# A new order of the start in a fused attention kernel on eight cores

**Profiler page.** One profiled execution on the slowest core, in us unless ns is written; L12 is line 12 of the kernel. 1 busy time (PEld: TensorE's weight loads), 2 busy tenths in 40 slices (PEclk: granted clock), 3 DMA queues, 4 the chain that ended last, 5 costly groups with the idle time before them and its releaser, 6 DMA issues.

```text
span 394.2 us, 8319 instructions; the slowest of 8 cores (391.2 to 394.2 us)
## 1 busy us (share of the span) xinstructions
PE 381.0 (97%) x2943; PEld 360.5 (91%) x2943; DVE 290.6 (74%) x554; ACT 247.1 (63%) x364; POOL 150.8 (38%) x126
## 2 busy tenths in 40 slices
PE   6899999999999999999999999999999999999992
PEld 5689899999999999999999999999999999999992
DVE  2676876859688695968869596886958688695845
ACT  4587776584858657484865748486575847656311
POOL 1244235170623517062361705336170532615141
PEclk9799999999999999999999999999999999999998
DMA  6100001002003030200303011030301103010112
GB/s 184 41 3 0 2 2 53 2 2 91 17 0 109 2 106 2 76 32 2 108 0 108 2 62 47 0 109 2 106 2 53 55 2 109 0 55 2 54 55 106
DMA packets 5367, 17.41 MB, mean 44 GB/s; under 512 B 848, under 2 KB 976, under 8 KB 5328
## 3 DMA queue, kind: packets, MB, share of 16 engines
q1 hardware_dynamic: 5184, 16.64, 12.2%
q10 hardware_dynamic: 144, 0.26, 0.2%
HBM read 8.51 MB, written 8.39 MB: 43 GB/s over the span
## 4 chain that ended last, share of the span: by engine, by line
PE 94%; DVE 2%; DMA 1%; issue 1%; ACT 1%; DVEq 0%; SPq 0%; POOLq 0%; ACTq 0%
PE att_ps L706 58%; PE score_ps L680 15%; PE turn_ps L695 4%; PE turn_ps L696 4%; PE turn_ps L697 4%; PE turn_ps L755 3%; PE turn_ps L649 2%; PE turn_ps L650 2%; PE turn_ps L648 2%; DMA x_sb<-x 1%; PE score_ps L669 1%; DVE neg_max L436 0%; DVE last_stats L529 0%; ACT probs L347 0%; DVE y_sb L514 0%
## 5 line engine op out<-in xcount | busy, mean ns | idle before, releaser
L706 PEld LDWEIGHTS att_ps<-values,probs 128*128 128x128 f32 x2048 | 245.5, 191 | 9.3
L706 PE MATMUL att_ps<-values,probs 128*128 128x129 f32 x2048 | 246.4, 275 | 0.0
L347 ACT ACTIVATE probs<-score_ps,neg_max 128x1024 f32<-128x1024 f32 x128 | 142.8, 1116 | 76.7 <-DVE neg_max L436 76.7
L436 DVE TENSOR_REDUCE neg_max<-score_ps 128x1 f32<-128x1024 f32 x128 | 154.9, 1220 | 23.6 <-PE score_ps L680 23.1
L680 PE MATMUL score_ps<-qb,qa 96*128 96x512 f32 x256 | 84.5, 420 | 0.9 <-ACT probs L347 0.4
L257 POOL TENSOR_TENSOR values<-vt,values 128x512 f32<-128x512 f32 (+1 forms) x30 | 25.0, 833 | 130.0 <-DVE values L465 130.0
L241 POOL TENSOR_TENSOR vt<-vt,value_bias 128x512 f32<-128x512 f32 x32 | 40.9, 1280 | 78.7 <-ACT vt L337 78.7
L680 PEld LDWEIGHTS score_ps<-qb,qa 96*128 96x128 f32 x256 | 40.4, 192 | 3.2 <-issue 1.6
L337 ACT COPY vt<-turn_ps 128x1024 f32<-128x1024 f32 x32 | 32.4, 1011 | 16.7 <-PE turn_ps L697 16.7
L490 DVE SCALAR_TENSOR_TENSOR pre<-att_ps,col_inv,vt 128x128 f32<-128x128 f32 x128 | 37.6, 346 | 6.3 <-DVE col_inv L484 2.8
L695 PE MATMUL turn_ps<-w_hi,x_hi 128*128 128x256 f32 x128 | 38.2, 298 | 1.7 <-DVE w_lo L449 1.5
(11 more groups left out here) (69 smaller groups left out, 258.1 us busy)
## 6 DMA issues: line engine op xcount, KB each, us to landing
x_sb<-x SPq DMA_DIRECT2D x15, 512.0 KB, 5.2
out<-y_sb SPq DMA_DIRECT2D x15, 512.0 KB, 2.9
x_sb<-x SPq DMA_DIRECT2D x2, 256.0 KB, 3.8
out<-y_sb SPq DMA_DIRECT2D x1, 256.0 KB, 2.1
out<-y_sb ACTq DMA_DIRECT2D x1, 256.0 KB, 2.3
adj_sb<-adj SPq DMA_DIRECT2D x1, 64.0 KB, 4.6
wq_sb<-wq_rep SPq DMA_DIRECT2D x1, 48.0 KB, 2.8
vec<-vectors SPq DMA_DIRECT2D x1, 3.0 KB, 4.7
```

Source lines behind the costliest of these rows:

```text
L347: act.activation(probs[:, p, k, :], score_ps[:, k % 2, :], ACT.Exp, bias=neg_max[:, p, k:k + 1], accum_out=row_sum[:, p, k:k + 1]).then_in ...
L436: dve.tensor_reduce(neg_max[:, b % 2, k:k + 1], score_ps[:, k % 2, :], AX.X, ALU.max, negate=True).then_inc(max_done, 1)
L706: done = pe.matmul(att_ps[:, (b * NO + g) % 2, at:at + VW], probs[:, b % 2, i, j * P:(j + 1) * P], values[:, b % 2, i, :], start=(i == 0 a ...
```

**Old kernel.**

- time, median of 3 runs: 395.12 us (394.37 to 395.79)
- span of the profiled execution, slowest core: 394.2 us
- spans of the eight cores: 391.2 to 394.2 us
- PE busy: 381.0 us (97%)
- DVE busy: 290.6 us (74%)
- ACT busy: 247.1 us (63%)
- POOL busy: 150.8 us (38%)
- chain that ended last, PE's share: 94%

**Computes.**

```python
x_q = jnp.einsum('dc,bcn->bnd', wq, x)          # 32 query channels, also the keys
x_k = jnp.einsum('dc,bcn->bdn', wq, x)
attn = softmax(jnp.einsum('bnd,bdm->bnm', x_q, x_k), axis=-1)
attn = attn / (EPS + attn.sum(axis=1, keepdims=True))
x_v = jnp.einsum('dc,bcn->bdn', adj, x) + bv[None, :, None]
x_r = jnp.einsum('bdn,bnm->bdm', x_v, attn)
t = jnp.einsum('dc,bcn->bdn', adj, x - x_r) + bt[None, :, None]
t = batchnorm(t, bn_mean, bn_var, gamma, beta)
out = layernorm(x + (x + relu(t)))
```

**Patch.** The small loads (`wq`, `vectors`, `adj`) are issued by ScalarE's queue, and maps 1 to 3 are requested only once map 0 has landed. The first projection is a plain fp32 product of the loaded map and `wq_sb`, into `att_ps`; the constants from `adj` go to `turn_ps`. GpSimd makes the low part of map 0. VectorE adds the bias of map 0's values while it reads them from PSUM, and ScalarE copies the other half of each block. The split of `wq` is moved behind the first scores. In the start slots, the second set of values moves from slot 3 to 2, attention of map 0 from slots 4, 6, 6, 7 to 3, 4, 5, 6, the projection of map 1 from slot 5 to 4. The dummy products change from 7 and 6 to 5, 2 and 3.

```diff
-        WARM = (7, 6)
+        WARM = (5, 2, 3)
@@ sync
             sp.dma_start(x_sb[:, 0, HALVES[0]], x[0][:, HALVES[0]]).then_inc(first_half_loaded, 16)
-            sp.dma_start(wq_sb[:, :], wq_rep).then_inc(wq_loaded, 16)
             sp.dma_start(x_sb[:, 0, HALVES[1]], x[0][:, HALVES[1]]).then_inc(x_loaded[0], 16)
-            sp.dma_start(vec[:, :], vectors).then_inc(vec_loaded, 16)
-            sp.dma_start(adj_sb[:, :], adj).then_inc(adj_loaded, 16)
+            sp.wait_ge(x_loaded[0], 16)
             for b in range(1, XSLOTS):
                 sp.dma_start(x_sb[:, b, :], x[b]).then_inc(x_loaded[b], 16)
@@ gpsimd
+            split_first_x(0)
+            split_first_x(1)
             split_x(1)
-            add_bias(0, 0)
             for k in range(NB):
                 scale_first_values(k)
-                if k == 1:
-                    add_bias(0, 1)
@@ scalar
+            def round_first_q(t, half):
+                act.wait_ge(q_done, half + 1)
+                act.copy(t[:, 0, HALVES[half]], att_ps[0:REP, half, :]).then_inc(q_rounded, 1)
+            def copy_first_adj(half):
+                act.wait_ge(vt_biased, half + 1)
+                act.copy(vt[:, 0, half * 4:half * 4 + 4, C:2 * C],
+                         turn_ps[:, :].rearrange("p (n w) -> p n w", n=4)[:, :, C:2 * C]).then_inc(vt_copied, 1)
...
+            act.dma_start(wq_sb[:, :], wq_rep).then_inc(wq_loaded, 16)
+            act.dma_start(vec[:, :], vectors).then_inc(vec_loaded, 16)
+            act.dma_start(adj_sb[:, :], adj).then_inc(adj_loaded, 16)
...
             round_x(0, 0)
+            for half in range(2):
+                round_first_q(qa, half)
+                round_first_q(qb, half)
+            act.wait_ge(const_mm, 1)
+            act.activation(adj_sT_neg[:, :], turn_ps[:, 0:C], ACT.Copy, scale=-1.0).then_inc(neg_copied, 1)
+            act.copy(w_hi[:, C:2 * C], turn_ps[:, 0:C]).then_inc(w_hi_done, 1)
+            act.wait_ge(const_mm, 3)
+            act.copy(w_hi[:, 0:C], turn_ps[:, BANK:BANK + C]).then_inc(w_hi_done, 1)
+            act.copy(value_bias[:, :], turn_ps[:, BANK + C:BANK + 2 * C]).then_inc(w_hi_done, 1)
+            round_x(0, 1)
             act.wait_ge(wq_loaded, 16)
             act.copy(wq_hi[:, :], wq_sb[:, :]).then_inc(wq_hi_done, 1)
...
             round_x(1)
             for t in range(START_SLOTS):
                 exponent(t // NB, t % NB)
-                if t == 1:
-                    copy_vt(0, 0)
-                if t == 3:
-                    copy_vt(0, 1)
+                if t == 0:
+                    copy_first_adj(0)
+                if t == 2:
+                    copy_first_adj(1)
@@ vector
+            def bias_first_values(half):
+                dve.wait_ge(vt_done, half + 1)
+                dve.tensor_tensor(vt[:, 0, 4 * half:4 * half + 4, 0:C],
+                                  turn_ps[:, :].rearrange("p (n w) -> p n w", n=4)[:, :, 0:C],
+                                  value_bias[:, None, :].broadcast_to([P, 4, C]), ALU.add).then_inc(vt_biased, 1)
...
+            split_first_q(0, 0)
+            split_first_q(1, 0)
+            split_first_q(1, 1)
+            adj_low_parts()
             for t in range(START_SLOTS):
                 row_max(t // NB, t % NB)
                 if t == 0:
-                    product_low_part()
+                    split_first_q(0, 1)
+                    bias_first_values(0)
+                    first_recip(0)
                 if t == 1:
-                    first_recip(0)
+                    dve.wait_ge(wq_hi_done, 1)
+                    dve.tensor_tensor(wq_lo[:, :], wq_sb[:, :], wq_hi[:, :].bitcast(F32),
+                                      ALU.subtract).then_inc(wq_lo_done, 1)
                 if t == 2:
                     first_recip(1)
-                if t == 5:
+                    bias_first_values(1)
+                if t == 4:
                     first_recip(2)
                     norm_shift()
@@ tensor
+                pe.wait_ge(wq_loaded, 16)
                 for h, cols in enumerate(HALVES):
...
+                    pe.matmul(att_ps[0:REP, h, :], wq_sb[:, :], x_sb[:, 0, cols], start=True,
+                              stop=True).then_inc(q_done, 1)
...
             for t in range(START_SLOTS):
                 scores(t // NB, t % NB)
                 if t == 1:
                     values_and_adj(0, 0)
+                if t == 2:
+                    values_and_adj(0, 1)
                 if t == 3:
-                    values_and_adj(0, 1)
+                    attend_first(0)
                 if t == 4:
-                    attend_first(0)
+                    attend_first(1)
+                    project(1)
                 if t == 5:
-                    project(1)
+                    attend_first(2)
                 if t == 6:
-                    attend_first(1)
-                    attend_first(2)
+                    attend_first(3)
                 if t == 7:
-                    attend_first(3)
                     values_and_adj(1, 0)
...
                 if t == 13:
                     project(2)
+                    attend_first_rest(0)
                 if t == 14:
-                    attend_first_rest(0)
                     attend_first_rest(1)
                     attend_first_rest(2)
```

More of the change, by code:

```diff
@@ L229, in _, with split_first_x @@
             pool.tensor_tensor(bn_inv[:, :], bn_veps[:, :], minus_half[:, :], ALU.pow).then_inc(bn_chain, 1)
+            def split_first_x(half):
+                cols = HALVES[half]
+                pool.wait_ge(x_hi_done, half + 1)
+                pool.tensor_tensor(x_lo[:, 0, cols], x_sb[:, 0, cols], x_hi[:, 0, cols].bitcast(F32),
+                                   ALU.subtract).then_inc(first_x_lo_done, 1)
             def split_x(b):
@@ L322, in round_x @@
                 act.copy(x_hi[:, b % 2, cols], x_sb[:, b % XSLOTS, cols]).then_inc(x_hi_done, inc)
+            def round_first_q(t, half):
+                act.wait_ge(q_done, half + 1)
+                act.copy(t[:, 0, HALVES[half]], att_ps[0:REP, half, :]).then_inc(q_rounded, 1)
             def round_q(b):
[L326 to L330, removed]
+                act.wait_ge(q_done, 2 * b + 2)
+                act.copy(qa[:, b % 2, :], turn_ps[0:REP, :]).then_inc(q_rounded, 2)
+                act.copy(qb[:, b % 2, :], turn_ps[0:REP, :]).then_inc(q_rounded, 2)
+            def copy_first_adj(half):
+                act.wait_ge(vt_biased, half + 1)
+                act.copy(vt[:, 0, half * 4:half * 4 + 4, C:2 * C],
+                         turn_ps[:, :].rearrange("p (n w) -> p n w", n=4)[:, :, C:2 * C]).then_inc(vt_copied, 1)
             def copy_vt(b, half):
@@ L368, in _ @@
             round_x(0, 0)
+            for half in range(2):
[8 more added lines that the diff above has]
+            round_x(0, 1)
             act.wait_ge(wq_loaded, 16)
             act.copy(wq_hi[:, :], wq_sb[:, :]).then_inc(wq_hi_done, 1)
[L371 to L374, removed]
             round_x(1)
-            act.wait_ge(const_mm, 3)
-            act.copy(w_hi[:, 0:C], att_ps[:, 1, 0:C]).then_inc(w_hi_done, 1)
-            act.copy(value_bias[:, :], att_ps[:, 1, C:2 * C]).then_inc(w_hi_done, 1)
             for t in range(START_SLOTS):
                 exponent(t // NB, t % NB)
-                if t == 1:
-                    copy_vt(0, 0)
-                if t == 3:
-                    copy_vt(0, 1)
+                if t == 0:
+                    copy_first_adj(0)
+                if t == 2:
+                    copy_first_adj(1)
                 if t == 4:
@@ L416, in _, with split_first_q, split_q @@
         def _(dve):
-            def split_first_x(half):
+            def split_first_q(part, half):
+                t, r = ((qa, 2 * D), (qb, D))[part]
                 cols = HALVES[half]
[L420 to L424, removed]
+                dve.wait_ge(q_rounded, 2 * half + 2)
+                dve.tensor_tensor(t[r:r + D, 0, cols], att_ps[r:r + D, half, :],
+                                  t[r:r + D, 0, cols].bitcast(F32), ALU.subtract).then_inc(q_split, 1)
+            def split_q(b, part):
                 t, r = ((qa, 2 * D), (qb, D))[part]
[L427 to L432, removed]
+                dve.wait_ge(q_rounded, 4 * b + 4)
+                dve.tensor_tensor(t[r:r + D, b % 2, :], turn_ps[r:r + D, :],
+                                  t[r:r + D, b % 2, :].bitcast(F32), ALU.subtract).then_inc(q_split, 2)
             def row_max(b, k):
@@ L437, in row_max, with adj_low_parts @@
                                   negate=True).then_inc(max_done, 1)
-            def adj_parts():
+            def adj_low_parts():
                 dve.wait_ge(w_hi_done, 1)
-                dve.tensor_scalar(adj_sT_neg[:, :], att_ps[:, 0, 0:C], -1.0, None, ALU.mult).then_inc(neg_copied, 1)
-                dve.tensor_tensor(w_lo[:, C:2 * C], att_ps[:, 0, 0:C], w_hi[:, C:2 * C].bitcast(F32),
```

(51 more changed lines are left out.)

**Forecast.** The prediction took TensorE to bound the kernel from about 30 us on, after a start chained through loads, ScalarE and VectorE. Values of map 1 4.0 us sooner: 395.1 less 4.0 gives 391.1 us, range 389.4 to 393.6 us.

**Effect.** New time over old: 1.0044, so close to no change.

| | kernel before | changed kernel |
|---|---|---|
| time, median of 10 runs each | 395.33 us | 396.73 us (396.22 to 397.96) |
| ratio to before | | 1.0044, 95% interval 1.003 to 1.0057 |
| span of the profiled execution, slowest core | 394.2 us | 394.8 us |
| PE busy | 381.0 us | 380.9 us |

The change made the kernel slower by 0.44%. Against the forecast of 391.1 us it is 5.6 us off, and on the other side of before.

What follows compares the result with a forecast made beforehand.

Steps and rivals of the forecast that it cites:

- attention starts ahead of the projection of map 1 and fills TensorE: Start slots: third maximum near 14.5 us instead of 18.95 us; attention ahead of the projection of map 1 fills TensorE.
- The projection in fp32: First projection: 512 columns take about 0.9 us; both halves end near 6 us, a little later at a low clock.
- a low clock in the new gaps: Start: this, or the load of map 1 held back, could take 1 to 2 us of the gain.
- The first scores: Start: first scores near 8.5 us instead of 12.05 us, 3.6 us sooner.
- The loads: Map 0: first half there at 3.82 us; second half, without 1.5 MB of other loads ahead, at about 4.5 us.
- The forecast's own terms: First scores: projection ends near 6 us, four half-map copies of about 0.62 us, last low part of 0.7 us.
- The base: Times of the kernel before that the gain was counted from: values of map 1 at 30.81 us, total 395.1 us.
- The forecast moment for the values of map 1: End of the start: values of map 1 near 26.8 us instead of 30.81 us, 4.0 us sooner.
- the step from the low parts at 24 us to the values at 26.8 us: Map 1: low parts of its queries start near 24 us instead of 27.63 us, its values near 26.8 us.
- The steady steps: After the start: both kernels do the same work on a full TensorE, so the 4.0 us gained stay.
- VectorE's bias holds back the second maximum: First values: VectorE adds the bias and waits for values inside its row of maxima, delaying the second; no size given.
- The way to the slower side that the prediction named: Start: waits for both sets of values and a low clock eat 4.0 us and 1 more: 396.2 us; slower, chance 0.04.

Runs made afterwards that it cites:

- a second profile of before: The kernel before, unchanged, run again for the spans of its eight cores: 395.77 us, ratio 1.0005.
- the best kernel: The changed kernel with TensorE's slots 3 to 7 in the order of before and eight dummy products instead of five: 393.60 us, ratio to before 0.9953.

**Why the prediction was wrong.**

It forecast 391.1 us, 4 us less than before's 395.1 us; measured were 396.73 us against 395.33 us.

**The main cause is the new order in which TensorE takes its work in the start**, which the prediction took for a gain ("attention starts ahead of the projection of map 1 and fills TensorE"). It did not fill TensorE; it left it idle for 2.15 us and held the values of map 1 back. Attention of map 0 does start 2.3 us sooner in the median core, 17.9 against 20.2 us. But a second row of attention (1.34 us) and the projection of map 1 (1.4 us) now stand ahead of the sixth block of scores in TensorE's queue. VectorE waits 1.84 us for those scores, so its following maximum and the low parts of map 1's queries come later, and the values of map 1 wait for them. The fourth row of attention was also put ahead of the maximum behind which VectorE makes its reciprocal: TensorE is idle 2.15 us, while GpSimd, which needs only that reciprocal, had been idle for 4.60 us. At the values of map 1 the median core is 0.3 us behind before (0.7 us behind a second profile of before) instead of 4.0 us ahead.

The old order put back alone took the gap away and won the median core 1.0 us (393.3 to 392.3 us), about what it had lost against before (392.4 us); the time fell only to 396.02 us, with an interval that overlaps the changed kernel's, because the slowest core stayed 2 us behind the median one. With eight dummy products (on zeros, to keep TensorE busy) instead of five ahead of the projection, the same exchange of the orders is clear of noise: 395.79 us with the new order, 393.60 us with the old, which is 0.47% faster than before. The new order put into the kernel before made it 398.19 us, 2.8 us slower (ratio 1.0069), with the same two waits; more than in the changed kernel, as a further block of scores came late there and five cores fell to the lower clock.

Which of the two waits costs how much was not run apart. On core 7, at full clock, the chain of waits runs through the late reciprocal to the last scores, behind which TensorE is free for the values of map 1 at 28.95 us; the low parts end at 28.81 us. The two ways end within 0.2 us of each other, so, as an estimate from these times, to undo one alone would win little. Where the gap brought the clock down, as on six cores with eight dummy products, it cost more.

**The projection in fp32** was put at 0.9 us for each half. The rate was right for full speed: with eight dummy products the best cores took 1.93 us for both halves, and first scores came 0.7 us sooner. In the changed kernel TensorE had idled from 3.87 us, and the projection took 3.70 us on five cores and 3.3 us on three. The prediction allowed 1 to 2 us for "a low clock in the new gaps", and outside its sum. The Trainium skill states in FP8 and Floating Point Precision, TensorE Precision Notes, that true fp32 takes four passes through the array; the traces agree, 1.93 us for two halves against 0.23 us for one fp32r product of 512 columns.

**The first scores** were forecast at 8.5 us and came at 11.1 us in the median core (12.51 us in the slowest). Besides the slow projection, two terms were missing from the sum. The loads: the first half was there at about 4.4 to 4.8 us instead of 3.82 us, and the second at 5.1 to 6.0 us, not at 4.5 us, though nothing but the small loads was requested beside them. The 1.5 MB of maps 1 to 3, which the prediction put ahead of the second half, are requested after it in the kernel before; with the old loads put back the first scores came 0.45 us later, so the new loads were worth that and no more. And the steps between the copies and the first scores: the negated constant, two products and three dummy products, which alone take 0.67 us, or 1.28 us on the late cores. The diff showed all of them. The forecast's own terms, 6 us, four copies of 0.62 us and 0.7 us, make 9.2 us end to end; which of them would overlap to give 8.5 us it did not say.

**The base** was the profile's slowest core, number 7, whose granted clock fell twice in the start (means 0.57 from 9 to 12 us and 0.66 from 15 to 20 us). It began attention at 22.16 us, 2.0 us behind the median core of that profile. So about 2 us of the 4 us forecast were the lateness of one core, which the change did not remove: over ten runs each the slowest core lay 1.8 us behind the median one, before and after. With eight dummy products that fell to 0.6 us. The forecast moment for the values of map 1, 26.8 us, is thus 1.8 us ahead of before's median core, not 4.0 us; the changed kernel's median core came at 28.9 us, with the old order at 27.9 us, with eight dummy products as well at 27.4 us. The last 0.6 us stay without a run; the step from the low parts at 24 us to the values at 26.8 us was also put 0.4 us shorter than the 3.2 us of its own two rows.

**The steady steps** behaved as forecast: from the values of map 1 to the end of the span it took 363.6 to 365.2 us on every core of every kernel, and from the scores of the sixteenth slot to the end of the span it took 347.6 us in before's slowest core and 347.9 us in the changed kernel's. That VectorE's bias holds back the second maximum was seen rightly: on core 3 it waited 0.24 us for the values and took 0.69 us. What that costs was not run.

The way to the slower side that the prediction named, waits for the two sets of values with a low clock, is not the one that was found, though the slow projection in it was real. The order of the slots was never doubted.

**What to carry to other kernels.**

On an engine that works its queue in order, more work ahead is not a gain in itself: ask which piece of it the engine with the longest chain waits for, and put that one first. Here that is the next block of scores, since each feeds a maximum, an exponential and then the next block. Nor should a piece stand in the queue ahead of the work that makes its input: the fourth row of attention waited for its reciprocal and everything behind it waited too. Earlier attention starved VectorE for 1.84 us and then TensorE itself for 2.15 us. And when the time is that of the slowest of eight cores, take milestones from the median core, and count how often a core is late: a small idle stretch of TensorE can cost its own length and the lower clock behind it.

**What the runs showed of the hardware that was not expected.**

**A clock that the records do not show.** In the first 20 us of the changed kernel the granted clock reads 1.00 on all eight cores, and yet the four records of the projection took 3.70 us on five of them where they take 1.93 us on the best cores with eight dummy products, and on cores 3 and 6 six dummy records took 1.28 us instead of 0.67 us. The duration of a known product tells the speed there, the clock column does not. The Trainium skill says in TensorE: Matmul & The Clock Gate, Seeing it yourself, that the clock events in a trace have been observed to be unreliable; these rows agree.

**The same gap brings the clock down on some cores and not on others.** The changed kernel had the 2.15 us gap on all eight cores, and one of them fell to 1.2 GHz behind it; with everything 0.7 us sooner six of eight did, and the granted clock stayed low for about 3 us. With the new order in the kernel before, where the gap ended at 27.9 to 30.4 us and not at 26.6 to 29.0 us, it was five of eight. So an earlier gap is not by itself the reason, and what decides is open.

**VectorE held for a whole instruction by GpSimd.** The timeline of the kernel before, and then of the changed kernel, core 3, where GpSimd splits map 0 at the same time:

```profile
9.25 0.16 DVE L543 SCALAR_TENSOR_TENSOR bn_scale<-vec,bn_inv 128x1 f32<-128x1 f32 x1 [0.55 <-POOL bn_inv L229]
```

```profile
7.02 1.26 POOL L233 TENSOR_TENSOR x_lo<-x_sb,x_hi 128x512 fp32r<-128x512 f32 x1
7.16 1.14 DVE L559 SCALAR_TENSOR_TENSOR bn_scale<-vec,bn_inv 128x1 f32<-128x1 f32 x1 [0.53 <-POOL bn_inv L227]
```

An operation on one column took 1.14 us instead of 0.16 us and ended with GpSimd's subtraction, in the best kernel as well, where it lies on the chain ahead of the first scores. The Trainium skill states in SBUF — State Buffer, Who interferes with whom, that a VectorE instruction with two inputs in SBUF contends with a GpSimd instruction that reads SBUF. The trace agrees; no run moved the subtraction away.
